# Retention's q, k and v from 32-bit products over whole copies of the turned input, in place of 16-bit halves

## The chip, the cores and the metric

The kernel runs on one core of one Trainium2 chip. Its time is device microseconds of that core. Five engines work side by side and are tied together by semaphores only: TensorE (PE, with its weight loads as PEld), VectorE (DVE), ScalarE (ACT), GpSimd (POOL) and SyncE (SP), which issues most DMAs.

## The reference, cut to what matters

A decoder of two layers works on `x` of shape 8 x 128 x 256 (8 batches of 128 tokens, 256 wide). Six parts follow each other, each closed by `x = layernorm(x + part(x))`. The fourth is a retention with rotated queries and keys:

```python
Q = _xpos(X @ W_Q)
K = _xpos(X @ W_K, downscale=True)
V = X @ W_V
D = _decay_matrix(S)
att = jnp.einsum('bnh,bmh->bnm', Q, K) * D[None]
return att @ V
```

The third part, ahead of it, is a mixture of 64 experts with a shared one. Its output is added up and normalized. That normalized `x`, turned so that its 256 features lie on the partitions, is the input of the products above.

## The kernel before, in words

The program is one list of instructions per engine, written by hand, stage after stage. There is no scheduler: an engine works through its list in the order of the code, and waits where a semaphore has not reached its number.

The end of stage 3 is `norm_all_pe` on TensorE, `norm_all_dve` on VectorE, `norm_all_pool` on GpSimd and `norm_hi` on ScalarE. For each of 8 batches, SP fetches the experts' six rows per token (`e_y_rows`) into SBUF, VectorE halves them by one addition (`halve`, L1162), TensorE adds the rest up in a bank by products with an identity (`gather_pe`, L1149 and L1153), VectorE takes mean and variance (`norm_stats`, L190 and L191), GpSimd works out `rstd` (L196, L197), and VectorE writes the normalized batch to `X` (`norm_apply`, L202). VectorE's list is staggered: statistics of batch b, the halving of batch b + 2, then the apply of batch b - 1. TensorE turns two batches at a time (`norm_transpose`, L213, four transposes into bank 6 or 7). It turns pair b // 2 - 1 after gathering batch b = 3, 5, 7, and the last pair at the end.

The turned input is kept as two 16-bit halves. ScalarE writes the high half `xTh` (`norm_hi`, L219), VectorE the remainder `xTl` (`norm_lo`, L225). The same is done with the weights `r_wf`, scaled by 256: ScalarE writes `r_wh` in one instruction (L1511), VectorE writes `r_wl` in three (`split_low_dve`, L1517), one in each of the loop steps b = 5, 6, 7.

Stage 4 on TensorE (`stage4_pe`) forms each product from three 16-bit ones: high by high, low weight by high input, high weight by low input. There are four q or k units u (two halves of the tokens by q and k), each of two banks of 128 x 512 (L1545), and eight v products of 128 x 256, one per batch (`values`, L1531). The order is u=0, v0, v1, u=1, v2, v3, u=2, u=3, v4 to v7. VectorE multiplies each unit's banks by the turning tables (L1599, four instructions a unit), GpSimd adds the parts (L1626), ScalarE copies v out (L1582). Then TensorE forms scores (L1560) and outputs (L1572) batch by batch, with VectorE fading the scores (L1610) and normalizing the sum (L183, L190, L202).

Of the kernel before, what the change touches and what calls it, by code (L numbers as in the profile page):

```python
# [6 lines left out]
F32 = mybir.dt.float32  # L7
F16 = mybir.dt.float16
# [3 lines left out]
ALU = mybir.AluOpType  # L12
ACT = mybir.ActivationFunctionType
AX = mybir.AxisListType

P = 128
# [38 lines left out]
def build_program(nc, ins, out):  # L55
    with ExitStack() as ctx:
# [159 lines left out]
        def norm_hi(act, n, p):  # L216

            act.wait_ge(done.t, n.t + p + 1)
            act.activation(xTh[:, :, p * 256:(p + 1) * 256], bank[6 + p % 2][:, :].rearrange("q (d t) -> q d t", d=DH),  # L219
                           ACT.Copy).then_inc(done.hi, 1)  # L220

        def norm_lo(dve, n, p):

            dve.wait_ge(done.hi, n.hi + p + 1)
            dve.tensor_tensor(xTl[:, :, p * 256:(p + 1) * 256], bank[6 + p % 2][:, :].rearrange("q (d t) -> q d t", d=DH),  # L225
                              xTh[:, :, p * 256:(p + 1) * 256], ALU.subtract).then_inc(done.lo, 1)
# [926 lines left out]
                mm = pe.matmul(bank[2 + b % 4][:, 0:D], ident[:, :], m.back[:, b, k, :], start=False, stop=(k == half - 1))  # L1153
            mm.then_inc(m.s["summed"], 1)

        def norm_all_dve(dve, chain, n, m, transposed, meanwhile=None):

            def halve(b):
                if b % 2 == 0:
                    dve.wait_ge(m.returned[b // 2], 32)  # L1160
                half = m.K // 2
                dve.tensor_tensor(m.back[:, b, 0:half, :], m.back[:, b, 0:half, :], m.back[:, b, half:m.K, :], ALU.add  # L1162
                                  ).then_inc(m.s["halved"], 1)

            halve(0)
            halve(1)
            for b in range(B + 2):
                if b < B:
                    dve.wait_ge(m.s["summed"], m.before["summed"] + b + 1)
                    norm_stats(dve, chain, n, b, bank[2 + b % 4][:, 0:D])  # L1170
                if b + 2 < B:
                    halve(b + 2)
                if meanwhile is not None and b >= 5:
                    meanwhile(dve, b - 5)
                if 1 <= b < B + 1:
                    norm_apply(dve, n, b - 1, bank[2 + (b - 1) % 4][:, 0:D])
                if transposed and b >= 3 and b % 2:
                    norm_lo(dve, n, b // 2 - 1)

        def norm_all_act(act, n, transposed):  # L1180
            for p in range(4 if transposed else 0):
                norm_hi(act, n, p)

        def norm_all_pe(pe, n, m, transposed, rest):
            for b in range(B):
# [126 lines left out]
        def stage3_act(act):  # L1312

            logits_act(act, e0)
            soft_act(act, e0)

            act.wait_ge(e0.s["tiled"], 1)
            for b in range(B):
                name_act(act, e0, b, e0.one[:, b, :, :])

            def shared_silu(n, at, lane):
                act.wait_ge(shared_up_done, n)
                act.activation(sact[:, lane, :], bank[at][:, 0:SW], ACT.Silu, scale=1.0 / WS).then_inc(shared_active, 1)

            def shared_copy(n, at, lane):
                act.wait_ge(shared_turned, n)
                act.activation(shidT[:, lane, 0:2, :].rearrange("p t n -> p (t n)"), bank[at][:, 0:2 * P], ACT.Copy)
                act.activation(shidT[0:SB, lane, 2, :], bank[at][0:SB, 2 * P:3 * P], ACT.Copy).then_inc(shared_copied, 1)

            def shared_act(act, turn, it, j, more):  # L1330
                if more and j % 8 == 1:
                    shared_silu(r * BESIDE + it * 2 + (j // 8 + 1), 6, 0)
                if more and j % 8 == 4:
                    shared_copy(r * BESIDE + it * 2 + (j // 8 + 1), 6, 0)

            rounds = read_rounds(act, e0)
            with act.Fori(0, rounds) as r:
                round_act(act, e0, r, shared_act)
            for i in range(2):
                shared_silu(rounds * BESIDE + (i + 1), 6 - 6 * i, i)  # L1340
            for i in range(2):
                shared_copy(rounds * BESIDE + (i + 1), 6 - 6 * i, i)
            norm_hi(act, n3, 0)
            split_high_act(act)
            for p in range(1, 4):
                norm_hi(act, n3, p)

        def stage3_dve(dve, chain):

# [61 lines left out]
                shared_add(rounds * BESIDE + (i + 1), 7 - 6 * i, slice(BESIDE + i, BESIDE + i + 1))  # L1411
            for part in range(3):
                masks_dve(dve, chain, part)
            norm_all_dve(dve, chain, n3, e0, True, split_low_dve)

        def stage3_pe(pe):

# [68 lines left out]
        att = scored("att", [P, 2, P])  # L1486
        retain = Region(4672, arena2)
        r_wf = retain("r_wf", [P, DH, 3, D])
        r_wh = retain("r_wh", [P, DH, 3, D], F16)
        r_wl = retain("r_wl", [P, DH, 3, D], F16)  # L1490
        turns = retain("turns", [P, 4, P])
        fade = retain("fade", [P, P])
        part = retain("part", [P, 2, 4, HALF])
# [12 lines left out]
            sp.dma_start(turns[:, :, :], ins["c_turns"].rearrange("c p t -> p c t")).then_inc(tables_in, 16)  # L1506
            sp.dma_start(fade[:, :], ins["c_fade"]).then_inc(tables_in, 16)

        def split_high_act(act):
            act.wait_ge(weights_in, 16 + 16 + 16)  # L1510
            act.activation(r_wh[:, :, :, :], r_wf[:, :, :, :], ACT.Copy, scale=WS).then_inc(weights_high, 1)  # L1511

        def split_low_dve(dve, c):

            if c < 3:
                dve.wait_ge(weights_high, 2 + 1)
                dve.scalar_tensor_tensor(out=r_wl[:, :, c, :], in0=r_wf[:, :, c, :], scalar=WS, in1=r_wh[:, :, c, :],  # L1517
                                         op0=ALU.mult, op1=ALU.subtract).then_inc(weights_low, 1)

        def stage4_pe(pe):  # L1520

            pe.wait_ge(weights_high, 2 + 1)
            pe.wait_ge(weights_low, 1 + 3)

            def values(b):
                if b >= 2:
                    pe.wait_ge(v_copied, b - 1)
                k = 0
                for d in range(DH):
                    for wp, xp in ((r_wh, xTh), (r_wl, xTh), (r_wh, xTl)):  # L1530
                        mm = pe.matmul(bank[4 + b % 2][:, 0:D], xp[:, d, b * P:(b + 1) * P], wp[:, d, 2, :],  # L1531
                                       start=(k == 0), stop=(k == 3 * DH - 1))
                        k += 1
                mm.then_inc(v_ready, 1)

            for u in range(4):
                th, qk = u // 2, u % 2
                pe.wait_ge(done.lo, n3.lo + 2 * th + 2)
                if u >= 2:
                    pe.wait_ge(turn_parts, 2 * (u - 1))  # L1540
                for o in range(2):
                    k = 0
                    for d in range(DH):
                        for wp, xp in ((r_wh, xTh), (r_wl, xTh), (r_wh, xTl)):
                            mm = pe.matmul(bank[2 * (u % 2) + o][:, :], wp[:, d, qk, o * P:(o + 1) * P],  # L1545
                                           xp[:, d, th * HALF:(th + 1) * HALF], start=(k == 0), stop=(k == 3 * DH - 1))
                            k += 1
                mm.then_inc(qk1_product, 1)
                for b in (2 * u, 2 * u + 1) if u < 2 else ():
                    values(b)  # L1550
# [26 lines left out]
        def stage4_act(act):  # L1577

            act.wait_ge(done.x, n3.x + B)
            for b in range(B):  # L1580
                act.wait_ge(v_ready, b + 1)
                act.activation(acc[:, b, :], bank[4 + b % 2][:, 0:D], ACT.Copy, scale=1.0 / WS).then_inc(v_copied, 1)  # L1582
            tables_act(act, e1)
            for p in range(4):
                act.wait_ge(done.t, n4.t + p + 1)
                act.activation(xTf[:, :, p * 256:(p + 1) * 256], bank[6 + p % 2][:, :].rearrange("q (d t) -> q d t", d=DH),
                               ACT.Copy).then_inc(done.lo, 1)

        def stage4_dve(dve, chain):

            dve.wait_ge(tables_in, 32)
            for u in range(4):
                qk = u % 2
                dve.wait_ge(qk1_product, u + 1)
                if u >= 2:
                    dve.wait_ge(turned, 2 * (u - 1))

                for i, (o, table) in enumerate(((0, 0), (1, 1), (1, 0), (0, 1))):
                    mm = dve.scalar_tensor_tensor(out=part[:, u % 2, i, :].rearrange("p (b t) -> p b t", b=4),  # L1599
                                                  in0=bank[2 * (u % 2) + o][:, :].rearrange("p (b t) -> p b t", b=4), scalar=1.0 / WS,  # L1600
                                                  in1=turns[:, 2 * qk + table, None, :].broadcast_to([P, 4, P]),
                                                  op0=ALU.mult, op1=ALU.mult)
                    if i % 2:
                        mm.then_inc(turn_parts, 1)

# [183 lines left out]
        def stage6_dve(dve, chain):  # L1789
# [79 lines left out]
            with dve.Fori(0, rounds) as r:  # L1869
# [5 lines left out]
                lists_dve(dve, m, r, next_where)  # L1875
                owners(r)
                round_dve(dve, m, r)
            norm_all_dve(dve, chain, n6, m, False)

        def stage6_pe(pe):  # L1880

# [159 lines left out]
```

## Time and profile before

| | |
|---|---|
| Time, median of 3 runs | 609.53 us (609.02 to 609.59) |
| The profiled execution's own time | 607.87 us |
| Its span, first to last instruction | 606.1 us |
| TensorE busy | 453.8 us, 75% of the span |
| VectorE busy | 329.8 us, 54% |
| GpSimd busy | 317.1 us, 52% |
| ScalarE busy | 149.3 us, 25% |
| Mean granted TensorE clock | 0.880 of full speed |

No engine is busy throughout. The share of busy time is a mean over stages with different limits, so what counts for a change in one stage is the chain of waits in that stage. The two levels of TensorE's clock are 1.2 and 2.4 GHz; a granted clock of 0.50 is the lower one, 1.00 the higher. A matmul's row shows the time from its start to its modelled end, which overlaps the next one's, so what a stream of matmuls costs is read from start to start, and a merged row of n of them covers n steps and one tail.

### The profile page before, as it was taken

The page shows a single profiled execution, that of the slowest core. Times are in us where ns is not written, and L with a number is a line of the kernel's source. Part 1 is how long each engine was busy: PE and PEld are TensorE (multiplying, and loading weights), DVE is VectorE, ACT ScalarE, POOL GpSimd, SP SyncE. Part 2 cuts the span into 40 slices and gives each one's busy share as a digit, 9 for nine tenths or more (in the row PEclk, how much of TensorE's full clock was granted, in tenths as well). Part 3 has the DMA queues.
Part 4 walks back from the last instruction along what each step waited for, and adds up shares of the span by engine and source line. Part 5 has one row for each costly group of instructions (what it writes and reads, how often), then busy time and mean ns, then how long its engine had stood idle before and what let it go on. Part 6 is the DMA issues. An engine that isn't in the chain of part 4 may idle for free.

```text
span 606.1 us, 10131 instructions
## 1 busy us (share of the span) xinstructions
PE 453.8 (75%) x3052; PEld 354.7 (59%) x3052; DVE 329.8 (54%) x1052; ACT 149.3 (25%) x384; POOL 317.1 (52%) x369
## 2 busy tenths in 40 slices
PE   3999989871369999999799668967335777566282
PEld 1656744361259888898787554645335766455162
DVE  4547879978504343343243556768673444443163
ACT  5322040021313333343333011143042222221000
POOL 7995620040177777777774133633005777777042
PEclk9999989996569999999989778998556889998597
DMA  8991010022958888889972940002053778673891
GB/s 286 356 383 39 1 52 1 1 98 59 271 145 249 265 256 252 260 258 254 282 216 78 338 151 2 1 2 69 8 156 93 221 244 238 215 224 102 279 317 44
DMA packets 63112, 102.55 MB, mean 169 GB/s; under 512 B 9985, under 2 KB 43745, under 8 KB 62945
## 3 DMA queue, kind: packets, MB, share of 16 engines
q1 hardware_dynamic: 52576, 73.52, 39.4%
q0 software_dynamic: 10496, 28.56, 15.4%
q8 instruction: 19, 0.31, 0.2%
q14 instruction: 21, 0.16, 0.1%
HBM read 76.54 MB, written 25.51 MB: 168 GB/s over the span
## 4 chain that ended last, share of the span: by engine, by line
PE 51%; DVE 15%; DMA 11%; POOL 8%; issue 7%; SPq 4%; ACT 1%; DVEq 0%; POOLq 0%; ACTq 0%
PE bank L1038 11%; PE bank L1046 9%; PE bank L577 5%; DMA arena<-token_rows,arena 5%; DMA arena<-e_y_rows 4%; PE bank L288 4%; POOL e_y_rows L1003 3%; PE bank L1027 3%; SPq L1142 3%; POOL arena L997 3%; PE bank L576 2%; PE bank L1545 2%; DMA e_y_rows<-arena 2%; PE bank L1430 2%; DVE stats L190 2%
## 5 line engine op out<-in xcount | busy, mean ns | idle before, releaser
L997 POOL DMA_INDIRECT arena<-token_rows,arena x104 | 100.9, 970 | 98.6 <-DVE arena L962 65.5
L1003 POOL DMA_INDIRECT e_y_rows<-arena x104 | 102.7, 988 | 34.8 <-issue 29.9
L1038 PE MATMUL bank<-arena 128*88 128x128 f32 (+1 forms) x832 | 115.1, 283 | 0.2
L1038 PEld LDWEIGHTS bank<-arena 128*88 128x88 f32 (+1 forms) x832 | 102.5, 167 | 1.3 <-ACT arena L1069 1.0
L1046 PE MATMUL bank<-arena 88*128 88x256 f32 (+1 forms) x336 | 92.7, 390 | 3.9 <-DVE arena L1120 3.7
L196 POOL TENSOR_SCALAR veps<-mv 128x1 f32<-128x1 f32 x48 | 18.2, 379 | 113.6 <-DVE mv L191 113.4
L1069 ACT ACTIVATE arena<-bank 128x256 f32<-128x256 f32 x104 | 40.0, 384 | 132.9 <-PE bank L1027 132.7
L1027 PE MATMUL bank<-ident,arena 128*128 128x128 f32 x208 | 42.5, 289 | 39.1 <-DMA arena<-token_rows,arena 39.1
L1119 DVE TENSOR_TENSOR arena<-arena 128x1 int32<-128x1 f32 x104 | 16.9, 163 | 94.0 <-PE bank L1046 72.8
L1046 PEld LDWEIGHTS bank<-arena 88*128 88x128 f32 (+1 forms) x336 | 57.4, 196 | 8.2 <-issue 3.9
L1027 PEld LDWEIGHTS bank<-ident,arena 128*128 128x128 f32 x208 | 29.5, 149 | 53.1 <-issue 23.6
L1153 PE MATMUL bank<-arena,ident 128*128 128x256 f32 x112 | 32.2, 434 | 23.5 <-DVE arena L1162 23.5
L1120 DVE TENSOR_SCALAR arena<-bank,arena 128x256 f32<-128x256 f32 x104 | 49.6, 477 | 0.0
L1077 ACT ACTIVATE arena<-bank 88x256 f32<-88x256 f32 (+1 forms) x104 | 35.3, 339 | 54.5 <-PE bank L1038 54.5
L558 POOL TENSOR_TENSOR arena<-arena 128x512 f32<-128x512 f32 x32 | 42.7, 1382 | 9.8 <-PE bank L288 6.1
L1153 PEld LDWEIGHTS bank<-arena,ident 128*128 128x128 f32 x112 | 24.3, 221 | 29.3 <-DVE arena L1162 25.1
L1098 DVE TENSOR_TENSOR arena<-bank,arena 96x128 f32<-96x128 f32 x40 | 11.5, 288 | 50.4 <-ACT arena L1077 42.1
L577 PE MATMUL bank<-arena 128*128 128x512 f32 x64 | 31.4, 608 | 1.6 <-DVE arena L641 1.6
L288 PE MATMUL bank<-arena 128*128 128x512 f32 x48 | 24.8, 657 | 9.1 <-DVE arena L444 9.1
L197 POOL TENSOR_TENSOR rstd<-veps,minus_half 128x1 f32<-128x1 f32 x48 | 28.5, 594 | 4.0
L1162 DVE TENSOR_TENSOR arena<-arena 128x768 f32<-128x768 f32 (+1 forms) x16 | 17.0, 1075 | 24.5 <-DMA arena<-e_y_rows 24.5
L455 DVE TENSOR_TENSOR arena<-bank,arena 128x512 f32<-128x512 f32 x32 | 19.9, 682 | 18.5 <-PE bank L300 15.1
(229 smaller groups left out, 715.1 us busy)
## 6 DMA issues: line engine op xcount, KB each, us to landing
arena<-in_up_dram SPq DMA_DIRECT2D x32, 352.0 KB
arena<-in_down_dram SPq DMA_DIRECT2D x32, 352.0 KB
e_y_rows<-acc SPq DMA_DIRECT2D x8, 1024.0 KB, 10.8
arena<-e_y_rows SPq DMA_DIRECT2D x8, 1024.0 KB, 11.8
arena<-e_y_rows SPq DMA_DIRECT2D x8, 768.0 KB, 9.9
arena<-in_up_dram SPq DMA_DIRECT2D x16, 384.0 KB
arena<-in_down_dram SPq DMA_DIRECT2D x16, 192.0 KB
arena<-in_filters_dram SPq DMA_DIRECT2D x1, 2048.0 KB, 12.5
```

Of the source, the lines that this page charges most:

```text
L288: mm = pe.matmul(dst[:, :], w, xT0[:, d, at], start=(d == 0), stop=(d == DH - 1))
L558: pool.tensor_tensor(products(h)[:, d, :].rearrange("p (b j i) -> p b j i", b=B, j=CJ), rows[:, :, :, None].broadcast_to([P, B, CJ, CJ]), ...
L577: pe.matmul(bank[u % 4][:, :], toep[:, h, 0:P], products(h)[:, d, :], start=not d, stop=True).then_inc(convolved, 1)
L997: pool.indirect_dma_start(out=m.xg[:, x % m.span, :], out_offset=None, in_=rows, in_offset=bass.IndirectOffsetOnAxis(ap=m.list[:, x:x + 1] ...
L1003: pool.indirect_dma_start(out=m.y_rows, out_offset=bass.IndirectOffsetOnAxis(ap=m.home[:, x % SLOTS:x % SLOTS + 1], axis=0), in_=m.y[:, x ...
L1027: mm = pe.transpose(bank[x % 2][:, d * P:(d + 1) * P], m.xg[:, x % m.span, d * P:(d + 1) * P], ident[:, :])
L1038: mm = pe.matmul(bank[2 + x % 2][0:m.im, i * P:(i + 1) * P], m.ring_up[:, x % SLOTS, c0:c0 + m.im], m.xgT[:, x % 2, d, :], start=(d == 0), ...
L1046: mm = pe.matmul(bank[4 + x % 2][:, 0:D], m.hid[0:m.im, x % 2, t * P:(t + 1) * P], m.ring_dn[0:m.im, x % SLOTS, t * D:(t + 1) * D], start= ...
L1069: act.activation(m.xgT[:, x % 2, :, :].rearrange("p d t -> p (d t)"), bank[x % 2][:, 0:DH * P], ACT.Copy).then_inc(m.s["tiles_copied"], 1)
L1077: act.activation(m.act[0:m.im, x % 2, :], bank[2 + x % 2][0:m.im, 0:w], ACT.Silu).then_inc(m.s["silu_done"], 1)
L1120: dve.tensor_scalar(m.y[:, x % SLOTS, :], bank[4 + x % 2][:, 0:D], m.share[:, x % 2, 0:1], None, ALU.mult).then_inc(m.s["y_copied"], 1)
L1153: mm = pe.matmul(bank[2 + b % 4][:, 0:D], ident[:, :], m.back[:, b, k, :], start=False, stop=(k == half - 1))
```

## The change

Input and weights of stage 4's products stay whole. ScalarE copies each turned pair out of its bank in two instructions of 128 x 256, 32-bit: the first 128 features go into the memory of `xTh`, the other 128 into that of `xTl`, both read as 32-bit values. VectorE no longer writes a remainder, for the input or for the weights, and ScalarE no longer writes a high half of the weights. TensorE multiplies 32-bit operands once in place of three 16-bit products. The scale of 256 goes, and with it the factor in the copies of v and in the turning multiplication, which becomes a plain `tensor_tensor`. The regions behind `r_wf` move down in their arena by the two halves' size. Stage 3's own products, and all else, are as they were.

```diff
+        def norm_whole(act, n, p):
+
+            act.wait_ge(done.t, n.t + p + 1)
+            for d, x in enumerate((xTh, xTl)):
+                move = act.activation(x[:, :, :].rearrange("p d t -> p (d t)").bitcast(F32)[:, p * 256:(p + 1) * 256],
+                                      bank[6 + p % 2][:, d * 256:(d + 1) * 256], ACT.Copy)
+            move.then_inc(done.lo, 1)
...
-        def norm_all_dve(dve, chain, n, m, transposed, meanwhile=None):
+        def norm_all_dve(dve, chain, n, m):
...
-                if meanwhile is not None and b >= 5:
-                    meanwhile(dve, b - 5)
                 if 1 <= b < B + 1:
                     norm_apply(dve, n, b - 1, bank[2 + (b - 1) % 4][:, 0:D])
-                if transposed and b >= 3 and b % 2:
-                    norm_lo(dve, n, b // 2 - 1)
...
-            norm_hi(act, n3, 0)
-            split_high_act(act)
-            for p in range(1, 4):
-                norm_hi(act, n3, p)
+            for p in range(4):
+                norm_whole(act, n3, p)
...
-        r_wh = retain("r_wh", [P, DH, 3, D], F16)
-        r_wl = retain("r_wl", [P, DH, 3, D], F16)
+        xt4 = [x[:, :, :].rearrange("p d t -> p (d t)").bitcast(F32) for x in (xTh, xTl)]
...
-            pe.wait_ge(weights_high, 2 + 1)
-            pe.wait_ge(weights_low, 1 + 3)
+            pe.wait_ge(weights_in, 16 + 16 + 16)
...
-                    for wp, xp in ((r_wh, xTh), (r_wl, xTh), (r_wh, xTl)):
-                        mm = pe.matmul(bank[4 + b % 2][:, 0:D], xp[:, d, b * P:(b + 1) * P], wp[:, d, 2, :],
-                                       start=(k == 0), stop=(k == 3 * DH - 1))
-                        k += 1
+                    mm = pe.matmul(bank[4 + b % 2][:, 0:D], xt4[d][:, b * P:(b + 1) * P], r_wf[:, d, 2, :],
+                                   start=(d == 0), stop=(d == DH - 1))
...
-                        for wp, xp in ((r_wh, xTh), (r_wl, xTh), (r_wh, xTl)):
-                            mm = pe.matmul(bank[2 * (u % 2) + o][:, :], wp[:, d, qk, o * P:(o + 1) * P],
-                                           xp[:, d, th * HALF:(th + 1) * HALF], start=(k == 0), stop=(k == 3 * DH - 1))
-                            k += 1
+                        mm = pe.matmul(bank[2 * (u % 2) + o][:, :], r_wf[:, d, qk, o * P:(o + 1) * P],
+                                       xt4[d][:, th * HALF:(th + 1) * HALF], start=(d == 0), stop=(d == DH - 1))
...
-                act.activation(acc[:, b, :], bank[4 + b % 2][:, 0:D], ACT.Copy, scale=1.0 / WS).then_inc(v_copied, 1)
+                act.activation(acc[:, b, :], bank[4 + b % 2][:, 0:D], ACT.Copy).then_inc(v_copied, 1)
...
-                    mm = dve.scalar_tensor_tensor(out=part[:, u % 2, i, :].rearrange("p (b t) -> p b t", b=4),
-                                                  in0=bank[2 * (u % 2) + o][:, :].rearrange("p (b t) -> p b t", b=4), scalar=1.0 / WS,
-                                                  in1=turns[:, 2 * qk + table, None, :].broadcast_to([P, 4, P]),
-                                                  op0=ALU.mult, op1=ALU.mult)
+                    mm = dve.tensor_tensor(part[:, u % 2, i, :].rearrange("p (b t) -> p b t", b=4),
+                                           bank[2 * (u % 2) + o][:, :].rearrange("p (b t) -> p b t", b=4),
+                                           turns[:, 2 * qk + table, None, :].broadcast_to([P, 4, P]), ALU.mult)
```

How it moves instructions, first on VectorE: the list at the end of stage 3 from the halving of batch 7 (128x768) to the first multiplication of stage 4, before. L1517 and L225 are the splits of weights and input.

```order
440 L1162 TENSOR_TENSOR arena<-arena 128x768
441 L1517 SCALAR_TENSOR_TENSOR arena<-arena 128x2x256
442 L202 TENSOR_SCALAR X<-bank,mv,rstd 128x256
443 L225 TENSOR_TENSOR xTl<-bank,xTh 128x2x256
444 L190 BN_STATS stats<-bank 128x6
445 L191 BN_AGGR mv<-stats 128x2
446 L1517 SCALAR_TENSOR_TENSOR arena<-arena 128x2x256
447 L202 TENSOR_SCALAR X<-bank,mv,rstd 128x256
448 L190 BN_STATS stats<-bank 128x6
449 L191 BN_AGGR mv<-stats 128x2
450 L1517 SCALAR_TENSOR_TENSOR arena<-arena 128x2x256
451 L202 TENSOR_SCALAR X<-bank,mv,rstd 128x256
```

The same place on VectorE in the changed kernel, where L1170 is the halving and L1578 the turning multiplication:

```order
439 L1170 TENSOR_TENSOR arena<-arena 128x768
440 L202 TENSOR_SCALAR X<-bank,mv,rstd 128x256
441 L190 BN_STATS stats<-bank 128x6
442 L191 BN_AGGR mv<-stats 128x2
443 L202 TENSOR_SCALAR X<-bank,mv,rstd 128x256
444 L190 BN_STATS stats<-bank 128x6
445 L191 BN_AGGR mv<-stats 128x2
446 L202 TENSOR_SCALAR X<-bank,mv,rstd 128x256 x2
447 L1578 TENSOR_TENSOR arena<-bank,arena 128x512 x16
```

Five splits have gone from between the halving of batch 7 and the last apply (three L1517, two L225); statistics and applies keep their order.

On TensorE, the start of stage 4 before: the last two pairs' transposes (L213), then u=0 and v0. A row x2 stands for the high-by-high and the low-weight product.

```order
380 L213 MATMUL bank<-ident,X 128x128 x8
381 L1545 MATMUL bank<-xTh,arena 128x512 x2
382 L1545 MATMUL bank<-xTl,arena 128x512
383 L1545 MATMUL bank<-xTh,arena 128x512 x2
384 L1545 MATMUL bank<-xTl,arena 128x512
385 L1545 MATMUL bank<-xTh,arena 128x512 x2
386 L1545 MATMUL bank<-xTl,arena 128x512
387 L1545 MATMUL bank<-xTh,arena 128x512 x2
388 L1545 MATMUL bank<-xTl,arena 128x512
389 L1531 MATMUL bank<-arena,xTh 128x256 x2
390 L1531 MATMUL bank<-arena,xTl 128x256
```

The same place in the changed kernel, where xTh and xTl are the memories of the first and the other 128 features:

```order
380 L213 MATMUL bank<-ident,X 128x128 x8
381 L1525 MATMUL bank<-xTh,arena 128x512
382 L1525 MATMUL bank<-xTl,arena 128x512
383 L1525 MATMUL bank<-xTh,arena 128x512
384 L1525 MATMUL bank<-xTl,arena 128x512
385 L1514 MATMUL bank<-arena,xTh 128x256
386 L1514 MATMUL bank<-arena,xTl 128x256
```

A unit u has four products in place of twelve, a v product has two in place of six. All stand behind the same transposes, in the same order.

## Rows read from the trace of the kernel before

**Rows 1.** The core's span and mean granted TensorE clock

```profile
core 0: 606.1 us, clock 0.880
```

**Rows 2.** Chain of waits, end of stage 3 to scores: start, us, what

```profile
368.64 4.28 PE bank L1545 x12
372.92 1.31 PE bank L1531 x12
374.23 2.59 PE bank L1545 x12
...
383.31 2.62 PE bank L1531 x24
```

**Rows 3.** TensorE in order of time: start, us of the merged row, what

```profile
361.20 0.60 PE L1149 MATMUL bank<-acc,ident 128*128 128x256 f32 x2
361.63 1.46 PE L1153 MATMUL bank<-arena,ident 128*128 128x256 f32 x6
362.94 0.59 PE L1149 MATMUL bank<-acc,ident 128*128 128x256 f32 x2
363.37 1.46 PE L1153 MATMUL bank<-arena,ident 128*128 128x256 f32 x6
...
367.98 0.66 PE L213 MATMUL bank<-ident,X 128*128 128x128 f32 x4 [1.98 <-DVE X L202]
```

**Rows 4.** TensorE in order of time, stage 2: 32-bit products of 512 columns

```profile
117.61 1.02 PE L576 MATMUL bank<-arena 128*128 128x512 f32 x2
118.47 1.02 PE L577 MATMUL bank<-arena 128*128 128x512 f32 x2
```

**Rows 5.** VectorE in order of time, last batches of stage 3's norm

```profile
361.96 0.69 DVE L1517 SCALAR_TENSOR_TENSOR arena<-arena 128x512 f16<-128x512 f32 x1
362.57 0.54 DVE L202 TENSOR_SCALAR X<-bank,mv,rstd 128x256 f32<-128x256 f32 x1
363.02 0.68 DVE L225 TENSOR_TENSOR xTl<-bank,xTh 128x512 f16<-128x512 f32 x1
363.62 0.42 DVE L190 BATCH_NORM_STATS2 stats<-bank 128x6 f32<-128x256 f32 x1
...
367.39 0.54 DVE L202 TENSOR_SCALAR X<-bank,mv,rstd 128x256 f32<-128x256 f32 x1
```

**Rows 6.** GpSimd in order of time: batch 7's rstd, and one in stage 4

```profile
365.94 0.57 POOL L196 TENSOR_SCALAR veps<-mv 128x1 f32<-128x1 f32 x1 [0.37 <-DVE mv L191]
366.59 0.57 POOL L197 TENSOR_TENSOR rstd<-veps,minus_half 128x1 f32<-128x1 f32 x1
...
390.11 0.29 POOL L196 TENSOR_SCALAR veps<-mv 128x1 f32<-128x1 f32 x1 [0.33 <-DVE mv L191]
```

**Rows 7.** Stretches: length, busy PE PEld DVE ACT POOL (x), clock, DMA, GB/s

```profile
121.50:124.60 3.10, 3.10 (x20) 2.92 (x21) 1.64 (x6) 0.00 (x0) 1.05 (x4) 1.00 0.41 137
366.00:368.00 2.00, 0.02 (x2) 0.02 (x1) 1.93 (x4) 0.60 (x1) 1.07 (x2) 1.00 0.00 0
368.80:372.10 3.30, 3.30 (x10) 1.07 (x8) 0.69 (x1) 0.47 (x1) 0.00 (x0) 0.50 0.06 10
372.20:385.90 13.70, 13.70 (x89) 8.18 (x86) 9.94 (x16) 2.68 (x7) 8.68 (x7) 1.00 0.01 1
```

**Rows 8.** TensorE in order of time, the start of the stretch from 121.5

```profile
121.46 0.70 PE L597 MATMUL bank<-X,ident 128*128 128x256 f32 x2 [1.97 <-DVE acc L632]
```

**Rows 9.** In order of time: last turning multiplications, first scores

```profile
380.75 5.07 DVE L1599 SCALAR_TENSOR_TENSOR arena<-bank,arena 128x512 f32<-128x512 f32 x8 [1.41 <-PE bank L1545]
...
385.88 1.16 PE L1560 MATMUL bank<-arena 128*128 128x128 f32 x8
```

**Rows 10.** Groups by line from 330 to 398: busy, mean ns, idle before

```profile
L1582 ACT ACTIVATE acc<-bank 128x256 f32<-128x256 f32 x8 | 3.1, 383 | 14.0 <-PE bank L1531 14.0
...
L219 ACT ACTIVATE xTh<-bank 128x512 f16<-128x512 f32 x4 | 2.4, 597 | 33.1 <-PE bank L213 33.1
...
L1511 ACT ACTIVATE arena<-arena 128x1536 f16<-128x1536 f32 x1 | 1.5, 1475 | 0.0
```

More of the change, by code:

```diff
@@ L1172, in norm_all_dve @@
                     halve(b + 2)
-                if meanwhile is not None and b >= 5:
-                    meanwhile(dve, b - 5)
                 if 1 <= b < B + 1:
                     norm_apply(dve, n, b - 1, bank[2 + (b - 1) % 4][:, 0:D])
-                if transposed and b >= 3 and b % 2:
-                    norm_lo(dve, n, b // 2 - 1)
-        def norm_all_act(act, n, transposed):
-            for p in range(4 if transposed else 0):
-                norm_hi(act, n, p)
         def norm_all_pe(pe, n, m, transposed, rest):
@@ L1413, in stage3_dve @@
                 masks_dve(dve, chain, part)
-            norm_all_dve(dve, chain, n3, e0, True, split_low_dve)
+            norm_all_dve(dve, chain, n3, e0)
         def stage3_pe(pe):
@@ L1507, in stage4_loads_sp @@
             sp.dma_start(fade[:, :], ins["c_fade"]).then_inc(tables_in, 16)
[L1509 to L1518, printed above, removed]
         def stage4_pe(pe):
-            pe.wait_ge(weights_high, 2 + 1)
-            pe.wait_ge(weights_low, 1 + 3)
+            pe.wait_ge(weights_in, 16 + 16 + 16)
             def values(b):
@@ L1527, in values @@
                     pe.wait_ge(v_copied, b - 1)
-                k = 0
                 for d in range(DH):
-                    for wp, xp in ((r_wh, xTh), (r_wl, xTh), (r_wh, xTl)):
-                        mm = pe.matmul(bank[4 + b % 2][:, 0:D], xp[:, d, b * P:(b + 1) * P], wp[:, d, 2, :],
-                                       start=(k == 0), stop=(k == 3 * DH - 1))
-                        k += 1
+                    mm = pe.matmul(bank[4 + b % 2][:, 0:D], xt4[d][:, b * P:(b + 1) * P], r_wf[:, d, 2, :],
+                                   start=(d == 0), stop=(d == DH - 1))
                 mm.then_inc(v_ready, 1)
@@ L1541, in stage4_pe @@
                 for o in range(2):
-                    k = 0
                     for d in range(DH):
-                        for wp, xp in ((r_wh, xTh), (r_wl, xTh), (r_wh, xTl)):
-                            mm = pe.matmul(bank[2 * (u % 2) + o][:, :], wp[:, d, qk, o * P:(o + 1) * P],
-                                           xp[:, d, th * HALF:(th + 1) * HALF], start=(k == 0), stop=(k == 3 * DH - 1))
-                            k += 1
+                        mm = pe.matmul(bank[2 * (u % 2) + o][:, :], r_wf[:, d, qk, o * P:(o + 1) * P],
+                                       xt4[d][:, th * HALF:(th + 1) * HALF], start=(d == 0), stop=(d == DH - 1))
                 mm.then_inc(qk1_product, 1)
@@ L1877, in stage6_dve @@
                 round_dve(dve, m, r)
-            norm_all_dve(dve, chain, n6, m, False)
+            norm_all_dve(dve, chain, n6, m)
         def stage6_pe(pe):
```

## The prediction, as put on record before the changed kernel ran

> **What bounds the kernel now.** I read the core's span and clock first, then the chain of waits around the change, then each engine in order of time, then the granted clock in stretches. The span is 606.1 us at a mean clock of 0.880 [rows 1]. The profiled execution took 607.87 us, 1.77 more than its span, while the median of the runs is 609.53. I sum against the profiled execution and add the difference to the median.
>
> The reader is to see two things in the chain. First, from 368.64 to 385.93 it is nothing but TensorE, in stage 4's products: the twelve of a q or k unit take 4.28 us once, and 2.59 us when they come again [rows 2]. So these products are the bound there, and every microsecond they gain or lose is the kernel's, since scores, outputs, stage 5 and stage 6 all follow from them and nothing later was started early. Second, ahead of it TensorE stands idle 1.98 us for VectorE's last apply (L202), before the last transposes at 367.98 [rows 3]. The splits that the change removes stand on VectorE in that stretch [rows 5].
>
> **The products (added cost).** Before, at full clock, a unit of twelve 16-bit products takes 2.59 us, and two v products (twelve instructions) take 1.31 us [rows 2]. Four units and four such pairs are 4 x 2.59 + 4 x 1.31 = 15.6 us; with the 4.28 - 2.59 = 1.69 us that the first unit loses to the lower clock it is 17.29, which is what the chain shows from 368.64 to 385.93.
>
> Afterwards there are 16 products of 512 columns and 16 of 256, 32-bit. Stage 2 has the same form as the first kind: one product shows as two matmul rows, and the next pair starts 118.47 - 117.61 = 0.86 us later [rows 4]. The second kind stands in the gathering of stage 3: eight rows, that is four products, from 361.20 to 362.94, so 1.74 / 4 = 0.435 us each, at full clock [rows 3]. The sum is 16 x 0.86 + 16 x 0.435 = 13.76 + 6.96 = 20.7 us. That is 20.7 - 15.6 = 5.1 us more. Four passes' worth of time takes the place of three. Weight loads cost nothing extra: in the gathering stream the loads of the same shape lie beside the products, and the pace above has them in it. I take 5.1, with 4.8 and 5.3 as ends for the reading of start times.
>
> **The wait at the end of the products.** Scores start at 385.88, when the last eight turning multiplications end (380.75 + 5.07 = 385.82) [rows 9]. That is about 0.1 us after TensorE was ready. With 32-bit products, v4 to v7 take 4 x 0.87 = 3.5 us after u=3, VectorE's four multiplications 5.07 / 2 = 2.5 us. VectorE is then done 1 us early, and that 0.1 us comes back. The new form of the multiplication (plain, without the factor) costs the same or less, and nothing waits for it: at 2.5 us a unit it stays well under TensorE's 3.4.
>
> **The splits on VectorE (gain).** Between the halving of batch 7 and the last apply, three weight splits and two input splits go. From start to start they take 0.61 us (361.96 to 362.57) and 0.60 us (363.02 to 363.62) [rows 5]; taking all five so is 3 x 0.61 + 2 x 0.60 = 3.0 us of VectorE. They do not all come back. What is late next is TensorE's gathering: batch 7's sum ends at 363.37 + 1.46 = 364.83 [rows 3], and no split stands ahead of it, since its halving is ahead of the first of them in VectorE's list. From there the new path is: statistics at 364.87 (0.42 and a gap), the aggregate at 365.32 (0.18), then GpSimd. Before, GpSimd's two instructions began at 365.94 and ended at 367.16 [rows 6]. The first of them took 0.57 us beside a split, and 0.29 us at 390.11 with none beside it [rows 6]. So veps from 365.60, rstd from 365.97 to 366.54, the apply from 366.62, and the transposes 0.59 us after the apply's start, as before (367.98 - 367.39): 367.2 in place of 367.98. The gain is 0.75 us. Its lower end is 0.45, if GpSimd's first instruction stays at 0.57; its upper end is 3.0, all of it, which is a rival below.
>
> **ScalarE.** The high half of the weights (1.475 us) goes, and each input copy becomes two of 128 x 256. A copy of that form from a bank takes 383 ns; the single copy took 597 [rows 10]. So each pair is ready about 0.17 us later, and that hides: u=0 needs only pairs 0 and 1, turned long before, and u=2 needs pair 3, copied some 0.8 us after its transposes while u=0, v0, v1 and u=1 run. The wait on the weights moves from the splits to the weights' own DMA, which had landed before ScalarE's L1511 read them: that instruction has no idle time in front of it [rows 10]. No DMA moves. v's copies stay at 383 ns against 0.87 us per v product.
>
> **Sum.** +5.1 - 0.1 - 0.75 = +4.25 us, provided the clock does what it did. Profiled execution 607.87 + 4.25 = 612.1; against the median 609.53 + 4.25 = 613.8.
>
> **The clock.** Before, TensorE was idle for almost all of 366 to 368, did the last transposes, began the products at 368.47, and the granted clock stood at 0.50 from 368.8 to 372.1 and at 1.00 from then on [rows 7]. That is the 1.69 us above. In the changed kernel the idle stretch is still there (gathering ends 364.83, transposes of pair 2 right behind it, then nothing until 367.2), so I keep the fall and its price: 3.4 us at half speed lose 1.7 us whatever is multiplied. The trace speaks for the other case too. After an idle stretch of 1.97 us in stage 2 [rows 8] the clock stayed at 1.00 [rows 7]. The idle time with its two sets of transposes shrinks by about 0.75 us here, so the fall is less sure than before.
>
> The Trainium skill (TensorE: Matmul & The Clock Gate, Part 4: PE-mode transpose) says that transposes do not count as activity for the clock. By that rule the four transposes at 367.98, and the four of the pair ahead of them, would not have held the clock up, which agrees with the fall, and it would fall in the changed kernel as well: 613.8. Without the rule the case below stands higher.
>
> **Rivals.**
> - The clock stays up in front of the 32-bit products. For it: rows 8, and the products begin earlier after the gathering. Against it: the idle stretch is still 1.8 us. It gives 613.8 - 1.7 = 612.1.
> - The splits were what starved TensorE, all of them. Then the last transposes come 3.0 us earlier, right behind the gathering, TensorE never idles and the clock does not fall: 5.1 - 0.1 - 3.0 - 1.7 = +0.3, 609.8, no change. For it: VectorE is busy 1.93 of the 2.00 us from 366 to 368, in which TensorE does nothing [rows 7]. Against it: batch 7's sum is not ready before 364.83, and statistics, two GpSimd instructions and the apply behind it take 2.3 us. It decides if the last transposes start before 366.
> - The clock falls once more in stages 5 and 6, because all of it starts 4 us later against whatever sets the clock there. The mean clock of 0.880 says that it falls in many places [rows 1]. One fall costs what this one does: 613.8 + 1.7 = 615.5. One fall fewer gives the first rival's time.
> - The change does not do what it says: a 32-bit product could run in fewer or more passes than in stage 2 because its operands sit in memory declared as 16-bit. Against it: the products of rows 4 are of the same shape and type, and lie in memory taken from an arena in the same way. One pass less in each would give 20.7 x 3/4 = 15.5, no added cost, and 608.6 or less.
>
> **How the numbers follow.** Forecast 613.8 with a chance of 0.55; the clock stays up, or one fall fewer later, 612.1 with 0.27; one fall more, 615.5 with 0.10; the splits in full, 609.8 with 0.04; fewer passes, 608.6 with 0.02; the rest, 0.02, is noise of other kinds. The range goes from 611.3 (612.1, less 0.8 for a product cost of 4.8 and a gain that runs a little larger) to 615.6. A measurement of this kernel can tell about 0.2% from no change, that is 1.2 us: 608.3 to 610.8 counts as the same. Slower holds 0.93, the same 0.05, faster 0.02.
>
> **What would show it.** In the changed kernel's trace a unit of q or k should take 3.44 us at full clock and two v products 1.74. Each product should show as two rows. The last transposes should start near 367.2 against a gathering that ends near 364.8, with GpSimd's rstd of batch 7, not VectorE's queue, in front of the last apply. Scores should start near 390.1 without a wait for VectorE. The time between scores' start and the end (606.1 - 385.9 = 220.2 us) should be unchanged but for the clock. I am wrong if products are paced otherwise, if TensorE waits for a copy or a load in stage 4, or if the stages behind change by more than the one fall allowed for.

## The result, and the profile after

The changed kernel takes 612.64 us (median of 7 runs, 610.28 to 616.30), against 608.53 us (607.35 to 609.59) for the kernel before beside it. The ratio is 1.0072, with a 95% interval of 1.0048 to 1.0096: slower by 4.4 us, between 2.9 and 5.8. The forecast ratio was 613.8 / 609.53 = 1.0070. Two further comparisons of the same kernel gave 1.0087 (1.0053 to 1.0122) and 1.0056 (1.0028 to 1.0083).

The sum came out. In the profile one of its terms did not, and another of the same size, far away, hid that. The profiled execution of the changed kernel took 611.95 us, with a span of 610.1 us and a mean clock of 0.875. These are its rows that answer to [rows 3] and [rows 5]: in order of time the last two gatherings and the transposes on TensorE, batch 7's statistics and last apply on VectorE, and `rstd` on GpSimd between them.

```profile
360.63 1.46 PE L1161 MATMUL bank<-arena,ident 128*128 128x256 f32 x6
362.36 1.46 PE L1161 MATMUL bank<-arena,ident 128*128 128x256 f32 x6
363.66 0.60 PE L213 MATMUL bank<-ident,X 128*128 128x128 f32 x4
363.86 0.43 DVE L190 BATCH_NORM_STATS2 stats<-bank 128x6 f32<-128x256 f32 x1 [0.66 <-PE bank L1161]
364.33 0.18 DVE L191 BATCH_NORM_AGGREGATE mv<-stats 128x2 f32<-128x6 f32 x1
364.60 0.22 POOL L196 TENSOR_SCALAR veps<-mv 128x1 f32<-128x1 f32 x1 [0.86 <-DVE mv L191]
364.90 0.57 POOL L197 TENSOR_TENSOR rstd<-veps,minus_half 128x1 f32<-128x1 f32 x1
365.50 0.54 DVE L202 TENSOR_SCALAR X<-bank,mv,rstd 128x256 f32<-128x256 f32 x1 [0.57 <-POOL rstd L197]
366.10 0.66 PE L213 MATMUL bank<-ident,X 128*128 128x128 f32 x4 [1.84 <-DVE X L202]
366.60 1.02 PE L1525 MATMUL bank<-xTh,arena 128*128 128x512 f32 x2
367.46 1.02 PE L1525 MATMUL bank<-xTl,arena 128*128 128x512 f32 x2
```

The reader is to see that VectorE now waits, 0.66 us for TensorE's sum and 0.57 us for GpSimd's `rstd`, where it had splits before. TensorE still waits 1.84 us. Batch 7's gathering starts at 362.36 and the last transposes at 366.10, 3.74 us later; before it was 367.98 - 363.37 = 4.61 [rows 3]. All comparisons below are made from the start of that gathering, since it lies up to four microseconds apart between profiles (361.3 to 365.6 in the nine in which the weight splits are not moved). The splits that the change removes ahead of that point are not behind this: from batch 4's gathering (355.94) to batch 7's (363.37) it was 7.43 us before, and 7.31 to 7.47 in the changed kernel's profiles.

From 366.60 to the first scores the changed kernel's TensorE is paced as in stage 2. These are the stretches of it with their granted clock (columns as in [rows 7]) and, in order of time, the first scores, which answer to [rows 9]:

```profile
364.00:366.00 2.00, 0.26 (x3) 0.02 (x1) 1.40 (x4) 0.66 (x2) 0.79 (x2) 1.00 0.00 0
366.60:370.00 3.40, 3.40 (x10) 1.52 (x9) 0.00 (x0) 0.66 (x2) 0.00 (x0) 1.00 0.06 10
370.00:387.20 17.20, 17.20 (x57) 10.62 (x56) 9.94 (x16) 2.69 (x7) 9.32 (x8) 1.00 0.00 1
```

```profile
387.24 1.05 PE L1539 MATMUL bank<-arena 128*128 128x128 f32 x8
```

The clock stays at 1.00 throughout, where before it was 0.50 for 3.3 us [rows 7]. So the products take 387.24 - 366.60 = 20.64 us. From batch 7's gathering to the scores it is 24.88 us, against 385.88 - 363.37 = 22.51 before: +2.37 us, not the +4.25 that was summed. From the scores to the end it is 610.1 - 387.24 = 222.9 us, against 220.2: +2.7 us that the sum did not have. The two profiled executions differ by 611.95 - 607.87 = 4.1 us, since batch 7's gathering began 1.0 us earlier here.

### The profile page after: what moved, and what is told of

Read it like the earlier page. It is cut to its first block and busy times, and to the rows that moved or that the text cites. A ratio compares the mean times of both kernels' runs of the same rounds, so it can differ in the third digit from the quotient of the medians.

```text
span 610.1 us, 10063 instructions
## 1 busy us (share of the span) xinstructions
PE 461.6 (76%) x3020; PEld 362.6 (59%) x3020; DVE 325.2 (53%) x1045; ACT 148.2 (24%) x387; POOL 316.1 (52%) x369
## 5 line engine op out<-in xcount | busy, mean ns | idle before, releaser
L1046 PE MATMUL bank<-arena 128*88 128x128 f32 (+1 forms) x832 | 117.3, 287 | 0.2
L1046 PEld LDWEIGHTS bank<-arena 128*88 128x88 f32 (+1 forms) x832 | 104.6, 170 | 1.2 <-ACT arena L1077 1.0
L1161 PE MATMUL bank<-arena,ident 128*128 128x256 f32 x112 | 34.5, 459 | 23.5 <-DVE arena L1170 23.5
L1161 PEld LDWEIGHTS bank<-arena,ident 128*128 128x128 f32 x112 | 26.0, 236 | 30.0 <-DVE arena L1170 25.1
L296 PE MATMUL bank<-arena 128*128 128x512 f32 x48 | 24.1, 641 | 10.3 <-DVE arena L452 10.3
L585 PE MATMUL bank<-arena 128*128 128x512 f32 x64 | 30.5, 593 | 1.6 <-DVE arena L649 1.6
L1170 DVE TENSOR_TENSOR arena<-arena 128x768 f32<-128x768 f32 (+1 forms) x16 | 17.0, 1075 | 24.3 <-DMA arena<-e_y_rows 24.3
```

What stands on the lines that cost most here:

```text
L585: pe.matmul(bank[u % 4][:, :], toep[:, h, 0:P], products(h)[:, d, :], start=not d, stop=True).then_inc(convolved, 1)
L1046: mm = pe.matmul(bank[2 + x % 2][0:m.im, i * P:(i + 1) * P], m.ring_up[:, x % SLOTS, c0:c0 + m.im], m.xgT[:, x % 2, d, :], start=(d == 0), ...
```

## The experiments

What is compared in each is one profile, from the start of batch 7's gathering, and the timed runs with their interval. Where the code of the stretch and the clock in front of it are the same, the profiles agree on it to 0.02 us, as the table shows, while the timed runs of one kernel spread over 2 to 12 us, so the mechanism is read from the first and only the total from the second. How often the clock falls at a given place in the timed runs, no profile shows. Each ratio is to the kernel before, run beside the kernel of that row. The other numbers are us, the first two columns from the start of batch 7's gathering.

| Kernel | to last transposes | to scores | scores to end | clock in front | ratio to before, 95% |
|---|---|---|---|---|---|
| before | 4.61 | 22.51 | 220.2 | falls | |
| changed | 3.74 | 24.88 | 222.9 | stays | 1.0072 (1.0048 to 1.0096) |
| changed, again | 3.74 | 24.88 | 221.9 | stays | 1.0087 (1.0053 to 1.0122) |
| changed, third | 3.74 | 24.88 | 222.8 | stays | 1.0056 (1.0028 to 1.0083) |
| fourth 16-bit product | 4.61 | 27.59 | 222.1 | falls | 1.0093 (1.0059 to 1.0127) |
| 32-bit, splits kept | 4.61 | 27.44 | 221.1 | falls | 1.0105 (1.0068 to 1.0141) |
| before, filled | 4.87 | 21.08 | 221.8 | stays | 1.0000 (0.9973 to 1.0027) |
| changed, filled in front | 3.74 | 24.88 | 220.9 | stays | 1.0031 (0.9987 to 1.0075) |
| changed, filled at the end | 3.74 | 24.87 | 220.3 | stays | 1.0020 (0.9995 to 1.0045) |
| 16-bit, weight splits moved | 3.76 | 19.97 | 220.5 | stays | 0.9966 (0.9937 to 0.9996) |
| the same, filled in front | 3.77 | 19.98 | 222.8 | stays | 0.9945 (0.9907 to 0.9982) |
| the same, filled twice | 3.77 | 19.97 | 220.9 | stays | 0.9946 (0.9917 to 0.9974) |

**The changed kernel again.** No edit.

> The changed kernel once more, unaltered, as the measure for the other runs beside it. By the record (product cost +5.1, end of the products -0.1, norm -0.75) it is 4.2 us slower than before when the clock falls in front of the products in both, and 2.5 us slower when it falls before only. If the spread of its times (610 to 616 us) comes from the clock alone, its 1.7 us per fall shows: runs apart by one or two such steps. A rival: the extra time lies behind stage 4, in stage 6's transfers, and then the stretch from the first scores to the end is over 2 us longer in the profile here too.

The clock stayed up in front again. The stretch behind stage 4 was 1.7 us longer than in before's profile, where the rival asked for over 2. It is one fall of the clock in the last norm, shown with the last experiment below.

**A fourth 16-bit product.** It measures the number of passes by itself.

```diff
-                    for wp, xp in ((r_wh, xTh), (r_wl, xTh), (r_wh, xTl)):
+                    for wp, xp in ((r_wh, xTh), (r_wl, xTh), (r_wh, xTl), (r_wl, xTl)):
```

> The kernel before with a fourth 16-bit product (low weight by low input) behind each three; the splits stay. By the theory that only the number of passes matters: 16 more of 512 columns at 0.216 us and 16 more of 256 at 0.109 us, +5.2 us, less 0.1 us at the end, so 5.1 us slower than before, a unit in 3.45 us at full clock, as long as the 32-bit unit. By the rival that a 32-bit product costs something of its own (its weight loads are slower), this kernel is clearly below the 32-bit one that keeps its splits.

27.59 - 22.51 = +5.08 us, with the same fall of the clock in both, where 5.1 was expected. In order of time, its last transposes and first scores:

```profile
366.59 0.66 PE L213 MATMUL bank<-ident,X 128*128 128x128 f32 x4 [1.98 <-DVE X L202]
...
389.57 1.06 PE L1560 MATMUL bank<-arena 128*128 128x128 f32 x8
```

The idle time of 1.98 us is before's own. The rival is refuted: to the scores this kernel takes 27.59 us, the 32-bit one that keeps its splits 27.44. At these shapes one 32-bit product costs what four 16-bit ones cost, to 0.2 us in 21.

**32-bit products, the splits kept.** VectorE's seven splits and ScalarE's high half run as before, with their results unused. The split of the input goes to a spare tile.

```diff
-            move.then_inc(done.lo, 1)
+            move.then_inc(done.hi, 1)
+        def split_idle(dve, n, p):
+            dve.wait_ge(done.hi, n.hi + p + 1)
+            dve.tensor_tensor(spare[:, :, :], bank[6 + p % 2][:, :].rearrange("q (d t) -> q d t", d=DH),
+                              spare_in[:, :, :], ALU.subtract).then_inc(done.lo, 1)
```

> The changed kernel with 32-bit products, but with VectorE's seven splits and ScalarE's high half of the weights left where they were, their results unused. Theory: it is slower than the changed kernel by the norm's 0.75 us (the profile of the change gave 0.87), and +5.0 us against before with the clock alike. Rival, that the splits were what starved TensorE: slower than the changed kernel by 3.0 us. In the profile the gap from the end of batch 7's gathering to the last transposes is 3.1 us here, against 2.3 us in the changed kernel.

The last transposes are at 4.61 again, 3.15 us behind the end of the gathering (2.28 in the changed kernel), so the splits' whole effect on the path is 4.61 - 3.74 = 0.87 us; the rival's 3.0 is refuted. The products start under the lower clock:

```profile
367.10:370.00 2.90, 2.90 (x5) 1.16 (x5) 0.69 (x1) 0.66 (x2) 0.00 (x0) 0.50 0.07 11
371.00:389.30 18.30, 18.30 (x60) 11.04 (x59) 9.93 (x16) 2.70 (x7) 9.30 (x8) 1.00 0.00 1
```

To the scores it is 27.44, which is +4.93 against before with the same fall of the clock, where 5.0 was expected. Against the changed kernel it is 27.44 - 24.88 = 2.56 us more: 0.87 of path, and 1.69 of clock that the expectation did not have. The timed ratios, 1.0105 here and 1.0087 for the changed kernel beside it, lie 1.1 us apart, each with an interval of 2 us to either side, so they don't settle it.

**Before, filled.** Sixteen unused products between the last two pairs' transposes.

```diff
             if transposed:
+                for i in range(16):
+                    pe.matmul(bank[0][:, 0:256], xTh[:, 0, 0:P], xTh[:, 0, 0:256], start=True, stop=True)
                 norm_transpose(pe, n, B // 2 - 1)
```

> The kernel before with 16 unused 16-bit products of 256 columns (1.75 us at full clock) into a free bank, between the transposes of pair 2 and those of pair 3, where TensorE stood idle for 1.97 us. By the clock theory the granted clock no longer falls in front of stage 4's products: the first unit takes 2.6 us in place of 4.28, and the kernel is 1.7 us faster than before, if it fell in the timed runs as well. If the fall has nothing to do with the idle stretch: no change. If the filler holds up the last transposes: up to 0.5 us slower.

In the profile it does what it should: to the scores 21.08 in place of 22.51, which is 1.69 for the clock less 0.26 by which the filler held up the transposes. In the timed runs nothing is to be seen (ratio 1.0000, 0.9973 to 1.0027). The gain of 1.43 us would be a ratio of 0.9976, inside that interval, so this run can't tell whether it is lost behind stage 4 or only not resolved, or whether before's clock falls here in the timed runs as it does in its profile.

**The changed kernel, filled in front.** Four unused 32-bit products at the same place.

> The changed kernel with four unused 32-bit products of 256 columns (1.74 us) in front of the last pair's transposes. In both profiles of the changed kernel the clock had stayed at 1.00 there already, so if that is its usual state the filler gains nothing: same time as the changed kernel, scores 24.9 us after the start of batch 7's gathering, or up to 0.3 us later because the filler ends late. If the timed runs of the changed kernel often had the fall, this one is up to 1.7 us faster than it.

24.88 to the scores, the same to 0.01 us. There was no fall left to prevent. Its ratio of 1.0031 has an interval (0.9987 to 1.0075) that holds the changed kernel's, and that holds no change as well.

**16-bit products, the weight splits moved.** They go from batches 5 to 7 into the time in which VectorE waits for batch 4's sum.

```diff
-                if meanwhile is not None and b >= 5:
-                    meanwhile(dve, b - 5)
...
+                if meanwhile is not None and b == 3:
+                    for c in range(3):
+                        meanwhile(dve, c)
...
-            norm_hi(act, n3, 0)
             split_high_act(act)
-            for p in range(1, 4):
+            for p in range(4):
                 norm_hi(act, n3, p)
```

> The kernel before, 16-bit products kept, with the three weight splits moved from batches 5 to 7 into VectorE's idle time after batch 3 (356.6 to 358.7), and ScalarE's high half ahead of its first copy. Theory, that the rest of the norm's path ends with GpSimd: the last transposes come 3.7 us after the start of batch 7's gathering in place of 4.6, the same as with no splits at all, since the split of pair 2 fits into the wait for rstd. As in the changed kernel the clock then need not fall: 0.9 us faster than before, or 2.6 us with the clock kept. Rival, that each split costs its own time: 4.6 - 1.8 = 2.8 us after the start of the gathering.

The input splits stay, and the path is nevertheless as short as with none: 3.76 us. In order of time on VectorE, the moved splits and the end of the norm:

```profile
359.24 1.88 DVE L1517 SCALAR_TENSOR_TENSOR arena<-arena 128x512 f16<-128x512 f32 x3
361.42 0.43 DVE L190 BATCH_NORM_STATS2 stats<-bank 128x6 f32<-128x256 f32 x1 [0.29 <-PE bank L1153]
...
368.15 0.51 DVE L202 TENSOR_SCALAR X<-bank,mv,rstd 128x256 f32<-128x256 f32 x1
368.65 0.69 DVE L225 TENSOR_TENSOR xTl<-bank,xTh 128x512 f16<-128x512 f32 x1
369.26 0.53 DVE L202 TENSOR_SCALAR X<-bank,mv,rstd 128x256 f32<-128x256 f32 x1
```

The three splits end 0.29 us before batch 4's statistics can start, and L225 fills the wait for `rstd`. The clock stays up here too, so the scores come at 19.97: 2.54 us sooner than before. The kernel is faster, 0.9966 (0.9937 to 0.9996).

**The same, filled in front, and filled twice.**

> The same with the filler of 16 products of 16 bit (1.75 us) in front of the last transposes. Clock at 1.00 through stage 4's products in every profile; scores 3.7 + 0.5 + 15.6 + 0.1 = 19.9 us after the start of batch 7's gathering, against 22.5 before. At best 2.6 us faster than before; if the filler holds up the last transposes by its excess over the shorter idle stretch, 0.3 us of it is lost.

> The same with eight more unused products (0.87 us) in front of the last norm's waits for the halving of batches 4 and 6. In both profiles of the changed kernel, and not in that of before, the clock fell there (batch 6's gathering 3.3 us in place of 1.9). If it falls there in many runs whatever stage 4 does, this is up to 1.5 us faster than the version without these fillers; if such falls are rare, no difference. If the filler runs into the halving it costs its own overlap, under 0.5 us each.

In front there was no fall left to prevent (19.98, 19.97). In the last norm batch 6's gathering ran at full clock in both profiles (1.99 us), with the second filler or without. Both are faster than before, 0.9945 and 0.9946 (up to 0.9982 and 0.9974), and not to be told from the one without filler. The best medians beside their own before are 606.42 and 606.44 against 609.82 us.

**The changed kernel, filled at the end,** and **a third profile of it**, on the same chip. The filler is two unused 32-bit products ahead of the last norm's waits for the halving of batches 4 and 6.

```diff
+            if m is e1 and b in (4, 6):
+                for i in range(2):
+                    pe.matmul(bank[0][:, 0:256], xt4[0][:, 0:P], xt4[0][:, 0:256], start=True, stop=True)
             pe.wait_ge(m.s["halved"], m.before["halved"] + b + 1)
```

> The changed kernel with two unused 32-bit products of 256 columns (0.87 us) ahead of the last norm's waits for the halving of batches 4 and 6. In its two profiles the granted clock fell in batch 6's gathering there (3.3 us in place of 1.99). If that fall belongs to the changed kernel, the gathering takes 1.99 us here and the run is 1.3 to 1.7 us faster than the plain one. If it was chance, no difference.

> The changed kernel unaltered, a third profile: does the clock stay at 1.00 in front of stage 4's products again, and does it fall in the last norm again? From the start of batch 7's gathering to the scores 24.9 us as in the other two if it stays, 26.6 if it falls. If the fall at the end is the change's, it is here too; if it is chance, it can be missing.

In order of time, batch 6's and batch 7's gathering in the last norm: first of the kernel before, then of the changed kernel's three profiles one after the other, then with the filler.

```profile
590.96 2.00 PE L1153 MATMUL bank<-arena,ident 128*128 128x256 f32 x8 [1.25 <-DVE arena L1162]
...
593.22 1.89 PE L1153 MATMUL bank<-arena,ident 128*128 128x256 f32 x8
```

```profile
593.35 3.38 PE L1161 MATMUL bank<-arena,ident 128*128 128x256 f32 x8 [1.90 <-DVE arena L1170]
...
597.29 1.89 PE L1161 MATMUL bank<-arena,ident 128*128 128x256 f32 x8
```

```profile
591.52 3.31 PE L1161 MATMUL bank<-arena,ident 128*128 128x256 f32 x8 [2.07 <-DVE arena L1170]
...
595.47 1.89 PE L1161 MATMUL bank<-arena,ident 128*128 128x256 f32 x8
```

```profile
594.07 3.58 PE L1161 MATMUL bank<-arena,ident 128*128 128x256 f32 x8 [1.98 <-DVE arena L1170]
...
598.02 1.89 PE L1161 MATMUL bank<-arena,ident 128*128 128x256 f32 x8
```

```profile
591.95 1.99 PE L1164 MATMUL bank<-arena,ident 128*128 128x256 f32 x8 [1.05 <-DVE arena L1173]
...
594.21 1.89 PE L1164 MATMUL bank<-arena,ident 128*128 128x256 f32 x8
```

The longer rows are products at half clock (0.50 from 593.9 to 597.1 in the first of the three) after an idle stretch of 1.90 to 2.07 us; here with 1.05 and 1.25 us there is no fall. From start to start the fall costs (597.29 - 593.35) - (593.22 - 590.96) = 1.68 us, and as much in the other two. From the start of batch 6's gathering to the end of the kernel it is 16.8 us in these three profiles, and 15.1 in each of the nine others. The length of the idle stretch alone does not decide: the changed kernel filled in front had 1.90 us at this place, the fourth 16-bit product 1.81 us, and both ran the gathering in 1.99 us.

TensorE waits there for VectorE's halving of batch 6, and the halving waits for a DMA, the one that brings the experts' rows. In order of time, first before, then the changed kernel's first profile:

```profile
589.67 1.23 DVE L1162 TENSOR_TENSOR arena<-arena 128x1024 f32<-128x1024 f32 x1 [1.48 <-DMA arena<-e_y_rows]
```

```profile
592.07 1.23 DVE L1170 TENSOR_TENSOR arena<-arena 128x1024 f32<-128x1024 f32 x1 [2.13 <-DMA arena<-e_y_rows]
```

This wait is 1.47 to 1.50 us in five of the twelve profiles and 2.04 to 2.42 in seven. The seven are five of the six with 32-bit products (not the one that keeps its splits) and two with 16-bit products (the fourth product, and the one filled twice), so it is not the changed kernel's alone.

Scores to end is 220.3 with the filler, against 221.9 to 222.9 without. The timed ratios are 1.0020 with it and 1.0056 without, and their intervals overlap: the profiles show the fall and its removal, the times agree with it without proving it.

## Why the prediction was right, point by point

The terms of the change itself, products and norm, were right in mechanism and size. That the total came out as well is luck, as far as the profiles show: the fall of the clock that was kept in the sum did not come, and another of the same price came where none was summed.

- **The product cost, +5.1.** Right. 20.64 us for the 32-bit products, where 20.7 was summed, and +5.08 for a fourth 16-bit pass alone, so nothing beyond the count of passes is needed to account for it. Every product shows as two rows, and no load or copy holds TensorE up.
- **The end of the products, -0.1.** Right. VectorE is done at 386.47, and scores start behind v7 at once, at 387.24. From the first product to the scores it is 20.64 us, against 385.88 - 368.47 - 1.69 = 15.72 without the fall before: +4.92 for this term and the one above, where 5.0 was summed.
- **The norm, -0.75.** Right in mechanism and close in size: 0.87. The 0.1 is in small steps: GpSimd's first instruction took 0.22 us with no split beside it, where 0.29 was taken from the nearest row, and the apply began 0.03 us behind `rstd`, where 0.08 was taken. The rival that all 3.0 us of the splits are on the path fell twice, with the splits kept and with the splits moved.
- **ScalarE's copies and the wait for the weights, nothing.** Right.
- **"I keep the fall and its price."** Wrong. In all eight profiles in which the last transposes come 3.8 us or less behind the start of batch 7's gathering, five of them with no filler in front, the clock stood at 1.00. In the three in which they come at 4.61 us it fell, and in the kernel before with the unused products filled in (4.87) it did not. That the stretch shrinks by about 0.75 us was named in the prediction, and not given the weight that it had: from the end of batch 7's gathering to stage 4's first product, with nothing but pair 2's and pair 3's transposes in between (365.35 and 367.98 before, 363.66 and 366.10 in the changed kernel), it is 3.64 us before (364.83 to 368.47) and 2.78 in the changed kernel (363.82 to 366.60). The fall that did not come is 1.69 us off the sum, and the first rival's time, 612.1, is what this term alone would have given. The Trainium skill's rule (TensorE: Matmul & The Clock Gate, Part 4: PE-mode transpose), that a transpose does not count as busy for the clock in the way that other products do, was read in the prediction as "it would fall in the changed kernel as well". These runs don't refute the rule, since both cases had the same transposes, but that conclusion from it failed: 1.84 us of idle time with transposes on either side did not bring the clock down.
- **The rest of the kernel, unchanged but for the clock.** The range allowed one fall more in stages 5 and 6, and the changed kernel has one, in the last norm, in all three of its unaltered profiles (3.38, 3.31 and 3.58 us in place of 2.00). Before's single profile has none there, and neither has the changed kernel's with the filler in front. The first profile is 4.1 us longer than before's. Of this, -1.0 lies ahead of batch 7's gathering in stage 3, +2.4 from there to the scores, +1.0 from the scores to batch 6's gathering in the last norm, and +1.7 from there to the end, which is the fall. The first and the third part can't be put down to the change. The first differs by as much between profiles of one kernel. The third stretch, 206.1 us here and 205.1 before, takes 205.1 to 206.1 in the six profiles with 32-bit products and 205.1 to 207.6 in the six with 16-bit ones.

What stays open: why the experts' rows land so that the idle time ahead of batch 6's gathering in the last norm is 1.9 to 2.1 us in the changed kernel and 1.25 in before, in an unedited stretch 200 us later. It is not 32-bit products as such, since the version with splits kept and 32-bit products did not have it, and a 16-bit version, the fourth product, had 1.81. And with 1.90 us there and no fall in the version filled in front, it is open as well whether the fall belongs to the changed kernel or came by chance in three profiles of three. That it hangs on the moment at which this stretch begins, against whatever sets the clock's times, is a guess that no run here tests. The product cost stands on any reading; whether the timed +4.4 us is +2.4 and a fall or +4.2 without is shown only in the profiles.

## What to carry to other kernels

Count passes, not instructions or bytes: at 512 and 256 columns one 32-bit product took the time of four 16-bit ones of the same shape, so replacing three by one is a third more TensorE time wherever TensorE is the bound, and the work that it saves on other engines is worth only what the next-late engine leaves of it. The saved splits were worth 0.87 us of their 3.0, and 0.85 of that was to be had by moving three of them into an idle stretch a few microseconds earlier, at no product cost. When a sum is confirmed by its total, check each term in the profile before it is believed.

## What the runs showed of the hardware that was not expected

- Two stretches that differ by less than a microsecond ended at different clocks. With 3.64 or 3.65 us from the end of the gathering to stage 4's first product, of which the longest idle time was 1.97 or 1.98, the clock fell in three profiles of three. With 2.77 to 2.79 us, of which the longest idle time was 1.84 to 1.86, it stayed in five of five. Stage 2 had 1.97 us of idle time between products and no fall [rows 7, 8], and the last norm falls at 1.90 in one profile and not in another, so idle time alone does not decide. Where between the two the change lies, and what else it hangs on, no run here shows.
- Once fallen, it cost the same 1.69 us for 16-bit and for 32-bit products. From the last transposes to the scores it is 22.51 - 4.61 = 17.90 with the fall and 21.08 - 4.87 = 16.21 without in 16 bits, 27.44 - 4.61 = 22.83 and 24.88 - 3.74 = 21.14 in 32 bits. The gathering of the last norm lost 1.68 us as well: in these cases the price is a time, not a number of products.
- A GpSimd instruction on one column took 0.22 us beside an apply out of a bank, and 0.57 us beside a split of two SBUF operands [rows 6].
